# A graph kernel of two message-passing layers: compare tables made a step ahead, message sums behind the units, and table clearing in one transfer per lot

## The chip, the cores and the metric

The kernel runs on one core of a Trainium2 chip. Its time is the device time of one execution in microseconds (us); it is measured in several runs and given as their median. TensorE, VectorE (DVE), ScalarE (ACT), GpSimd (POOL) and SyncE (SP) each run their own queue of instructions and meet at semaphores. DMAs are issued by SP, ACT and GpSimd.

## The reference

A graph of N = 3,125 nodes with D = 128 features has E = 53,125 edges, sorted by `dst`; the list is symmetric (each edge stands in both directions, and each node has a loop).

```python
def layernorm(x): return (x - mean(x)) / sqrt(var(x) + 1e-5)

h = relu(layernorm(x))                                  # stage one
side = segment_sum(edge_weight[:, None] * h[dst], src)  # sum at the source node
x = x + (h + 3 * side) / 4

h = relu(layernorm(x))                                  # stage two
m = h[src] + edge_attr
ex = exp(m - segment_max(m, dst)[dst])
a = ex / segment_sum(ex, dst)[dst]
agg = segment_sum(m * a, dst)
out = x + relu(agg @ mlp_w.T + mlp_b) * scale + h
```

## The kernel before

**Groups and steps.** The edges are cut into G = 104 groups of 512 (four lanes of 128). Stage one takes one group in each of its steps 0 to 103, in a permuted order (`ORDER`), and has 12 more steps, 104 to 115, for the sums that are left. Since edges are sorted by `dst`, the target nodes of a group lie within a window of 64 rows of `h_table` (the normalized x in DRAM).

In step n
- TensorE spreads the group's relative targets over 64 partitions (`ps_mt`, L954), DVE compares them with the partition number, which gives the 0/1 matrix `here` (L1272, "mark"), and TensorE multiplies it with the window `hwin`, one matmul per lane (`ps_b`, L963, "messages");
- ScalarE scales the messages by the edge weight into one of 8 slots of `msg` (L759) and puts the source's number within its block beside them, so that a row has 132 columns;
- GpSimd issues four indirect DMAs (L674), which scatter the 512 rows into `sorted_table` in DRAM.

The places of the rows are found for four groups (a batch) at a time: in the first step of four TensorE spreads the blocks (L898) and DVE counts them (L1208, L1210), in the second L908 and L911 and DVE's L1217 to L1228 find the places, in the third TensorE turns them (L918) and DVE keeps them (L1234).

**Lots and units.** `sorted_table` has five lots, which hold the messages of steps 0 to 7, 8 to 47, 48 to 79, 80 to 95 and 96 to 103. A lot has, for each of the 25 blocks of source nodes, room for a fixed number of rows (`LOT_ROOM`), of which at least `LOT_LEAST` get written; the rest must be zero and is cleared by DMAs from `zeros`. Once the lot's scatters are done, its rows are read back in units: a unit is a DMA of up to 8 rows per partition into a ring of six buffers (L522), a table that compares each row's number with 0 to 124 (DVE L1245, into one of two buffers `picks`), and a sum by matmuls over rows and table (TensorE L937, into `ps_sum`). `add_side` (L1258) adds a chunk of four blocks to `xs`. The units of lots 0 to 3 are dealt out to the steps by `SPANS`: 16 to 22, 56 to 83, 88 to 107 and 108 to 113. Those of lot 4 come after the steps; their tables are made by GpSimd (L685), row by row. Then follow the second layer norm, `h2_table`, and stage two.

**Queues.** Each engine's order is the order of the code. SP issues, in its own loop over n, the window load of step n (from step 8 on once the messages of step n - 8 are summed), clears, the loads of units of step n - 4, and later the loads of `edge_attr`. The clears stand behind windows 2, 3, 4 and 5 (lots 1 to 4); lot 0's is issued before. DVE turns the edge lists to floats (`lists_to_float`) inside the first layer norm, behind its second chunk.

Of the kernel before, what the change touches and what calls it, by code (L numbers as in the profile page):

```python
# [40 lines left out]
P = 128  # L41
# [9 lines left out]
LOTS = ((1, 114, 2, 100), (5, 120, 8, 672), (4, 112, 7, 528), (2, 112, 4, 240), (1, 114, 2, 100))  # L51
RING = 6
RING_ROWS = 8
PICKS = 2
# [7 lines left out]
def gnn_kernel(nc, x, src, dst, edge_attr, edge_weight, mlp_w, mlp_b, scale, out):  # L62
# [37 lines left out]
    CLEARS = []  # L100
    for q in range(len(LOTS)):
        rows = LOT_ROOM[q] - LOT_LEAST[q]
        cuts = -(-rows // P)
        CLEARS.append([(LOT_LEAST[q] + rows * i // cuts, LOT_LEAST[q] + rows * (i + 1) // cuts)
                       for i in range(cuts)])
# [34 lines left out]
    def places(q, r0, r1):  # L140

        return bass.AP(sorted_table.tensor, (LOT_AT[q] + r0) * ROW,
                       [[ROW, r1 - r0], [LOT_ROOM[q] * ROW, NBLK], [1, ROW]])
# [8 lines left out]
    with ExitStack() as ctx:  # L152
# [103 lines left out]
        zeros = m[:, :, :, :].rearrange("p s j c -> p (s j c)")[:, 0:NBLK * ROW].rearrange("p (a c) -> p a c", c=ROW)  # L256
# [224 lines left out]
        def _(sp):  # L481
# [11 lines left out]
            sp.dma_start(h_table[N:N + WINDOW, :], zeros[0:WINDOW, 0, 0:D]).then_inc(pad_cleared, 16)  # L493
# [20 lines left out]
            def load_unit(u):  # L514
                q, c, some = UNITS[u]
                if u == FIRST_OF[q]:
                    for s in range(SLOTS):
                        sp.wait_ge(scattered[s], 16 * LANES * len(range(s, LOT_END[q], SLOTS)))
                    sp.wait_ge(cleared[q], 16 * len(CLEARS[q]))
# [6 lines left out]
            for n in range(STEPS + AHEAD):  # L526
# [10 lines left out]
                if n in range(2, 2 + LAST):  # L537
                    clear_lot(n - 1)
# [13 lines left out]
                if n in range(3 * SLOTS, 4 * SLOTS):  # L552
                    if n == 3 * SLOTS:
                        sp.wait_ge(pad_cleared, 16)
                        for q in range(len(LOTS)):
                            sp.wait_ge(cleared[q], 16 * len(CLEARS[q]))
# [57 lines left out]
        def _(pool):  # L614
# [52 lines left out]
            for n in range(G):  # L667
# [3 lines left out]
                if n == 0 or lot_of(n) != lot_of(n - 1):  # L671
                    pool.wait_ge(cleared[lot_of(n)], 16 * len(CLEARS[lot_of(n)]))
# [5 lines left out]
            for u in range(FIRST_OF[LAST], len(UNITS)):  # L678
# [202 lines left out]
        def _(pe):  # L881
# [4 lines left out]
            for t, bank, loaded, count_ in (  # L886
                    (w_g, ps_cap[:, 0, :], lists_loaded, 16 * 9), (low_f, ps_mt[:, 1, :], low_done, 1),
                    (src_f, ps_sum[:, 0, :], src_real, 1), (rel_f, ps_sum[:, 1, :], rel_done, 1)):
                pe.wait_ge(loaded, count_)
# [703 lines left out]
```

## Time and profile before

| | |
|---|---|
| runs | 1304.12, 1312.31, 1313.41 us; median 1312.31 |
| profiled execution | 1310.91 us, span 1309.2 us |
| mean granted TensorE clock | 0.797 |
| busy, share of the span | PE 75%, PEld 62%, DVE 56%, ACT 43%, POOL 66% |
| moved by DMA | 142.49 MB, mean 109 GB/s |

The span runs from the first to the last instruction of the profiled execution. PE is TensorE's matmuls and PEld its weight loads. The granted clock is a share of 2.4 GHz: 0.50 is 1.2 GHz. A number in brackets behind an instruction is how long its engine had been idle, and the arrow who ended it; "issue" means that it waited for nothing that the profile shows.

### The profile page before, as it was taken

To read this page: it belongs to the slowest core of one execution; us is meant where nothing else is said; L and a number is where in the kernel's file an instruction comes from. 1 tells how busy PE (TensorE), PEld (TensorE's weight loads), DVE (VectorE), ACT (ScalarE), POOL (GpSimd) and SP (SyncE) were. 2 spreads that over 40 slices of the span, in tenths; PEclk is the share of its full clock that TensorE was granted. 3 is DMA by queue.
4 is the path that set the end of the run, shared out by engine and by line. 5 is a ranking of instruction groups with operands and counts; after the bars stand their busy time and mean duration, and the time that the engine had idled before them with its cause. 6 is when DMAs were issued, how large, how long until landed. Compare 5 with 4: busy or idle time off the path is not lost.

```text
span 1309.2 us, 19334 instructions
## 1 busy us (share of the span) xinstructions
PE 979.6 (75%) x5311; PEld 807.4 (62%) x5311; DVE 728.4 (56%) x1105; ACT 565.1 (43%) x1760; POOL 858.9 (66%) x928
## 2 busy tenths in 40 slices
PE   2447789974778778887887367787877777877986
PEld 1335677753667667676777346666666666666765
DVE  7225335422333333433355467878787777878884
ACT  3113123322111111211110467777777777778774
POOL 5438767777776454574454677777777777777751
PEclk9999655555665665666698689999999999999897
DMA  7972421212534342333375233333333333334311
GB/s 191 234 175 88 141 91 61 65 62 81 148 107 125 84 102 82 99 118 104 119 197 168 61 85 105 105 108 100 108 100 108 102 108 100 108 101 108 99 49 51
DMA packets 104996, 142.49 MB, mean 109 GB/s; under 512 B 18999, under 2 KB 69325, under 8 KB 104929
## 3 DMA queue, kind: packets, MB, share of 16 engines
q1 hardware_dynamic: 77489, 85.57, 25.1%
q0 software_dynamic: 26624, 55.43, 14.5%
q10 hardware_dynamic: 816, 0.70, 0.2%
q8 instruction: 29, 0.48, 0.2%
q14 instruction: 38, 0.31, 0.1%
HBM read 95.38 MB, written 46.25 MB: 108 GB/s over the span
## 4 chain that ended last, share of the span: by engine, by line
POOL 36%; PE 34%; issue 18%; DVE 7%; ACT 2%; DMA 1%; ACTq 0%; SPq 0%; DVEq 0%; POOLq 0%
POOL msg L695 29%; PE ps_sum L937 15%; PE ps_b L963 10%; POOL sorted_table L674 5%; DVE bank L1245 4%; PE ps_mt L954 3%; PE ps_cap L918 3%; POOL bank L685 2%; DVE ps_cap L1208 1%; PE ps_cap L898 1%; ACT hs L723 1%; PE ps_cap L908 1%; PE ps_sum L1024 0%; DMA ring<-sorted_table 0%; DMA msg<-h_table,rows 0%
## 5 line engine op out<-in xcount | busy, mean ns | idle before, releaser
L674 POOL DMA_INDIRECT sorted_table<-msg,place_t x416 | 409.5, 984 | 245.5 <-ACT msg L759 129.4
L695 POOL DMA_INDIRECT msg<-h_table,rows x416 | 397.5, 956 | 137.8 <-issue 126.5
L759 ACT ACTIVATE msg<-ps_b,w_t 128x128 f32<-128x128 f32 x416 | 118.8, 368 | 452.6 <-PE ps_b L963 452.6
L937 PE MATMUL ps_sum<-ring,bank 112*125 112x128 f32 (+2 forms) x1150 | 220.5, 371 | 108.3 <-DVE bank L1245 95.9
L937 PEld LDWEIGHTS ps_sum<-ring,bank 112*125 112x125 f32 (+2 forms) x1150 | 206.8, 278 | 119.5 <-issue 114.3
L1024 PEld LDWEIGHTS ps_sum<-bank 128*128 128x128 f32 x1664 | 207.1, 196 | 55.2 <-issue 50.9
L963 PE MATMUL ps_b<-hwin,bank 64*128 64x128 f32 x832 | 191.6, 399 | 53.6 <-issue 36.7
L963 PEld LDWEIGHTS ps_b<-hwin,bank 64*128 64x128 f32 x832 | 164.1, 291 | 94.9 <-issue 90.4
L1024 PE MATMUL ps_sum<-bank 128*128 128x64 f32 x1664 | 201.6, 275 | 2.1 <-DVE bank L1383 2.1
L1272 DVE TENSOR_SCALAR bank<-ps_mt,part_col 64x512 f32<-64x512 f32 x104 | 76.8, 739 | 210.7 <-PE ps_mt L954 210.6
L1376 DVE TENSOR_TENSOR_SCAN bank<-ps_cap,bank 128x511 f32<-128x511 f32 x104 | 133.2, 1281 | 3.7
L1372 DVE TENSOR_TENSOR_SCAN bank<-ps_cap,bank 128x512 f32<-128x512 f32 x104 | 132.7, 1276 | 0.4
L1399 DVE TENSOR_TENSOR m<-m,msg 128x512 f32<-128x512 f32 x104 | 72.6, 698 | 102.7 <-DMA msg<-h_table,rows 102.5
L1002 PE MATMUL ps_cap<-cap_g,identb 104*128 104x512 bf16 x104 | 41.7, 401 | 104.7 <-DVE bank L1376 104.7
L1012 PE MATMUL ps_b<-m,minus 128*128 128x512 f32 x208 | 112.4, 623 | 0.0
L782 ACT ACTIVATE far<-iota_w,rel_minus 128x64 f32<-128x64 f32 x416 | 110.6, 340 | 0.0
L1002 PEld LDWEIGHTS ps_cap<-cap_g,identb 104*128 (+1 forms) x104 | 10.1, 97 | 127.7 <-issue 102.6
L1245 DVE TENSOR_TENSOR bank<-ps_mt,ring 112x875 f32<-112x875 f32 (+4 forms) x70 | 78.1, 1123 | 18.8 <-PE ps_sum L937 9.8
L775 ACT COPY bank<-ps_mt 128x512 f32<-128x512 f32 x104 | 61.1, 587 | 61.9 <-PE ps_mt L1034 61.6
L1034 PE MATMUL ps_mt<-ident,m 128*128 128x128 f32 x416 | 64.6, 279 | 17.1 <-DVE m L1399 17.1
L1383 DVE TENSOR_TENSOR bank<-m,ps_b 128x512 f32<-128x512 f32 x104 | 69.2, 666 | 6.9 <-ACT ps_b L822 6.6
L1010 PEld LDWEIGHTS ps_b<-ident,bank 128*128 128x128 f32 x416 | 66.9, 204 | 4.0 <-issue 1.9
(153 smaller groups left out, 1007.1 us busy)
## 6 DMA issues: line engine op xcount, KB each, us to landing
m<-in_edge_attr_dram SPq DMA_DIRECT2D x103, 256.0 KB
ring<-sorted_table SPq DMA_DIRECT2D x25, 495.0 KB
ring<-sorted_table SPq DMA_DIRECT2D x25, 404.2 KB
sorted_table<-msg,place_t POOLq DMA_INDIRECT x416, 2.5
msg<-h_table,rows POOLq DMA_INDIRECT x416
sorted_table<-m SPq DMA_DIRECT2D x4, 1650.0 KB, 13.2
ring<-sorted_table SPq DMA_DIRECT2D x12, 470.2 KB
ring<-sorted_table SPq DMA_DIRECT2D x12, 462.0 KB
```

The lines of the kernel that those rows point to most:

```text
L674: nc.gpsimd.indirect_dma_start(sorted_table[:, :], bass.IndirectOffsetOnAxis(ap=place_t[:, n, j:j + 1], axis=0), msg[:, s, j, :], None).th ...
L695: nc.gpsimd.indirect_dma_start(gathered[:, g % LANDING, j, :], None, h2_table[:, :], bass.IndirectOffsetOnAxis(ap=rows[:, g, j:j + 1], axi ...
L759: copied = nc.scalar.activation(msg[:, s, j, 0:D], ps_b[:, b, j, :], ACT.Copy, scale=w_t[:, g, j:j + 1])
L782: nc.scalar.activation(far[:, j, :], iota_w[:, :], ACT.Abs, bias=rel_minus[:, bass.ds(g, 1), j:j + 1].rearrange("p a j -> p (a j)")) \
L937: mm = pe.matmul(ps_sum[0:NP_, k % 2, at:at + D], picks[0:of, t, i * wide + r, :], ring[0:of, u % RING, i * wide + r, 0:D], start=(r == 0) ...
L963: mm = pe.matmul(ps_b[:, b, j, :], here[:, b, j, :], hwin[:, s, :], start=True, stop=True)
L1012: pe.matmul(ps_b[:, b, :, :].rearrange("p j c -> p (j c)"), minus[:, :], m[:, (k - 2) % SLOTS, :, :].rearrange("p j c -> p (j c)"), start= ...
L1024: mm = pe.matmul(ps_sum[:, b, q * WINDOW:(q + 1) * WINDOW], ec[:, b, q, j, :], oh[:, b, j, :], start=(j == 0), stop=(j == LANES - 1))
L1245: nc.vector.tensor_tensor(picks[0:of, u % PICKS, 0:wide, :], nodes[0:of, :].rearrange("p (a n) -> p a n", a=1) .to_broadcast([of, wide, NP_]),
L1272: nc.vector.tensor_scalar(here[:, n % 2, :, :], ps_mt[0:WINDOW, 0, :].rearrange("p (e j) -> p j e", j=LANES), part_col[0:WINDOW, 0:1], Non ...
L1372: nc.vector.tensor_tensor_scan(now, ps_cap[:, 0, :], mt[:, b, :], before, ALU.min, ALU.max).then_inc(scan_done, 1)
L1376: nc.vector.tensor_tensor_scan(back, ps_cap[:, 0, GROUP - 1:0:-1], back, mx[:, c, GROUP - 1:GROUP], ALU.min, ALU.max) \
```

## The change

1. The third buffer of `picks`, and `pick_unit` of step n + 1 in DVE's step n. Of lot 4's units DVE makes every other table.
2. TensorE's step n is now: spread, the batch's matmul, the units, and last the messages of step n; before, the messages of step n - 1 stood behind the spread.
3. One transfer clears a lot: 32 partitions, each with the zeros of 4 to 9 neighbouring rows, for 25 blocks. The clears of lots 2, 3 and 4 stand behind windows 12, 16 and 20. Lot 3's `LOT_LEAST` is 224 instead of 240, so that its rest divides by 32.
4. The list work stands behind the layer norm. `rows` and `rel_minus` are turned in steps 2 to 5.

```diff
-LOTS = ((1, 114, 2, 100), (5, 120, 8, 672), (4, 112, 7, 528), (2, 112, 4, 240), (1, 114, 2, 100))
+LOTS = ((1, 114, 2, 100), (5, 120, 8, 672), (4, 112, 7, 528), (2, 112, 4, 224), (1, 114, 2, 100))
-PICKS = 2
+PICKS = 3
+CLEARERS = 32
...
+    def spare_places(q):
+
+        return bass.AP(sorted_table.tensor, (LOT_AT[q] + LOT_LEAST[q]) * ROW,
+                       [[CLEAR_ROWS[q] * ROW, CLEARERS], [LOT_ROOM[q] * ROW, NBLK], [1, CLEAR_ROWS[q] * ROW]])
...
             def clear_lot(q):
-                for r0, r1 in CLEARS[q]:
-                    sp.dma_start(places(q, r0, r1), zeros[0:r1 - r0, :, :]).then_inc(cleared[q], 16)
+                sp.dma_start(spare_places(q), zeros[0:CLEARERS, 0:CLEAR_ROWS[q] * ROW]
+                             .rearrange("p (a c) -> p a c", a=1).to_broadcast([CLEARERS, NBLK, CLEAR_ROWS[q] * ROW])) \
+                  .then_inc(cleared[q], 16)
...
+            CLEAR_STEPS = (2, 12, 16, 20)
...
-                if n in range(2, 2 + LAST):
-                    clear_lot(n - 1)
+                if n in CLEAR_STEPS:
+                    clear_lot(1 + CLEAR_STEPS.index(n))
...
-            for u in range(FIRST_OF[LAST], len(UNITS)):
+            for u in range(FIRST_OF[LAST] + 1, len(UNITS), 2):
...
             for n in range(STEPS):
-                if n < G:
-                    g = ORDER[n]
-                    if n >= 1:
-                        pe.wait_ge(here_done, n)
-                    pe.matmul(ps_mt[0:WINDOW, 0, :], identb[0:G, g:g + 1].to_broadcast([G, WINDOW]), near_g[:, :],
-                              start=True, stop=True).then_inc(near_spread, 1)
-                if 1 <= n <= G:
-                    b, s = (n - 1) % 2, (n - 1) % SLOTS
+                if 1 <= n < G:
                     pe.wait_ge(here_done, n)
...
+                    spread_near(n)
...
                 for u in units_at(n):
                     sum_unit(u)
+                if n < G:
+                    b, s = n % 2, n % SLOTS
+                    pe.wait_ge(here_done, n + 1)
+                    pe.wait_ge(win_loaded[s], (n // SLOTS + 1) * 16)
+                    if n >= 2:
+                        pe.wait_ge(msg_ready, n - 1)
...
-                for u in units_at(n):
+                for u in units_at(n + 1):
                     pick_unit(u)
...
+            pick_unit(FIRST_OF[LAST])
             for c, ch in enumerate(CHUNKS):
+                if c % 2 == 0 and c + 2 < NCH:
+                    pick_unit(FIRST_OF[LAST] + c + 2)
                 add_side(LAST, c)
```

**TensorE, three steps with units of lot 1.** Before: L954 is the spread, L963 the messages, L918, L898 and the like the batch's matmuls, L937 the unit.

```order
L963 MATMUL ps_b<-hwin,bank 128x128 x4
L918 MATMUL ps_cap<-batch_of,bank 128x4 x4
L937 MATMUL ps_sum<-ring,bank 125x128 x8
L954 MATMUL ps_mt<-near_g,identb 64x512
L963 MATMUL ps_b<-hwin,bank 128x128 x4
L937 MATMUL ps_sum<-ring,bank 125x128 x8
L954 MATMUL ps_mt<-near_g,identb 64x512
L963 MATMUL ps_b<-hwin,bank 128x128 x4
L898 MATMUL ps_cap<-block_g,batches 100x512
L937 MATMUL ps_sum<-ring,bank 125x128 x8
```

Now, with L945 the spread, L989 the messages, L916 and L896 the batch's, L938 the unit:

```order
L945 MATMUL ps_mt<-near_g,identb 64x512
L916 MATMUL ps_cap<-batch_of,bank 128x4 x4
L938 MATMUL ps_sum<-ring,bank 125x128 x8
L989 MATMUL ps_b<-hwin,bank 128x128 x4
L945 MATMUL ps_mt<-near_g,identb 64x512
L938 MATMUL ps_sum<-ring,bank 125x128 x8
L989 MATMUL ps_b<-hwin,bank 128x128 x4
L945 MATMUL ps_mt<-near_g,identb 64x512
L896 MATMUL ps_cap<-block_g,batches 100x512
L938 MATMUL ps_sum<-ring,bank 125x128 x8
```

The messages have moved from between spread and unit to behind the unit, and are those of the same step.

**SP, the first window loads.** Before, from window 2 on (rows between the DMAs read the window's start from `base_row`; they are left out):

```order
L535 DMA hwin<-h_table 64x128
L497 DMA sorted_table<-m 96x25x132 x3
...
L535 DMA hwin<-h_table 64x128
L497 DMA sorted_table<-m 128x25x132 x2
...
L535 DMA hwin<-h_table 64x128
L497 DMA sorted_table<-m 104x25x132 x2
```

Now:

```order
L535 DMA hwin<-h_table 64x128
L494 DMA sorted_table<-m 32x25x1188
...
L535 DMA hwin<-h_table 64x128
...
L535 DMA hwin<-h_table 64x128
...
L535 DMA hwin<-h_table 64x128
```

Lot 1's clear is one DMA in the same place; those behind windows 3 and 4 are gone from here.

## Rows read from the trace of the kernel before

**Rows 1.** Groups by line: busy us, mean ns of one; idle before, who ended it

```profile
L674 POOL DMA_INDIRECT sorted_table<-msg,place_t x416 | 409.5, 984 | 245.5 <-ACT msg L759 129.4
...
L1272 DVE TENSOR_SCALAR bank<-ps_mt,part_col 64x512 f32<-64x512 f32 x104 | 76.8, 739 | 210.7 <-PE ps_mt L954 210.6
```

**Rows 2.** Timeline of GpSimd in stage one: start us, duration us

```profile
36.95 1.22 POOL L674 DMA_INDIRECT sorted_table<-msg,place_t  x1 [13.33 <-ACT msg L759]
...
57.02 0.96 POOL L674 DMA_INDIRECT sorted_table<-msg,place_t  x1 [4.92 <-ACT msg L759]
...
73.16 0.96 POOL L674 DMA_INDIRECT sorted_table<-msg,place_t  x1 [11.39 <-ACT msg L759]
...
88.24 0.96 POOL L674 DMA_INDIRECT sorted_table<-msg,place_t  x1 [10.33 <-ACT msg L759]
...
104.89 7.24 POOL L674 DMA_INDIRECT sorted_table<-msg,place_t  x1 [0.30 <-DVE place_t L1234]
...
320.39 0.96 POOL L674 DMA_INDIRECT sorted_table<-msg,place_t  x1 [0.30 <-issue]
...
677.65 0.96 POOL L674 DMA_INDIRECT sorted_table<-msg,place_t  x1 [0.30 <-issue]
```

**Rows 3.** Busy us by stretch (instructions); last: clock, DMA share, GB/s

```profile
320.39:678.61 358.22, 280.15 (x1301) 242.47 (x1302) 126.78 (x185) 60.54 (x246) 215.11 (x224) 0.62 0.42 115
...
745.05:1309.20 564.15, 435.32 (x2876) 350.72 (x2876) 432.04 (x552) 411.81 (x1169) 403.00 (x421) 0.95 0.35 96
32.00:64.00 32.00, 14.83 (x51) 10.67 (x51) 9.17 (x14) 5.32 (x24) 15.63 (x16) 1.00 1.15 233
680.00:690.00 10.00, 9.34 (x83) 8.98 (x82) 7.90 (x9) 0.00 (x0) 0.00 (x0) 1.00 0.93 263
```

The busy times are those of PE, PEld, DVE, ACT and POOL.

**Rows 4.** Timeline of the start: list work, clears, messages of step 3

```profile
10.17 1.36 DVE L1147 CAST src_f<-src_g 104x512 f32<-104x512 int32 x1 [2.76 <-DMA w_g<-in_edge_weight_dram]
...
29.66 11.09 SPq L497 DMA_DIRECT2D sorted_table<-m  x3
...
53.52 2.04 PE L963 MATMUL ps_b<-hwin,bank 64*128 64x128 f32 x8 [9.65 <-issue]
```

**Rows 5.** Timeline of TensorE, units of lot 1 (a record is a half matmul)

```profile
360.01 3.19 PE L937 MATMUL ps_sum<-ring,bank 120*125 120x128 f32 x16 [3.29 <-DVE bank L1245]
...
367.73 3.50 PE L937 MATMUL ps_sum<-ring,bank 120*125 120x128 f32 x16 [2.30 <-DVE bank L1245]
...
372.58 2.03 PE L918 MATMUL ps_cap<-batch_of,bank 100*128 100x4 f32 x8
...
376.07 3.75 PE L937 MATMUL ps_sum<-ring,bank 120*125 120x128 f32 x16 [1.47 <-DVE bank L1245]
...
382.42 3.75 PE L937 MATMUL ps_sum<-ring,bank 120*125 120x128 f32 x16
...
499.01 1.40 PE L937 MATMUL ps_sum<-ring,bank 120*125 120x128 f32 x5 [1.47 <-DVE bank L1245]
...
534.67 1.61 PE L937 MATMUL ps_sum<-ring,bank 120*125 120x128 f32 x6 [1.47 <-DVE bank L1245]
```

**Rows 6.** Timeline of TensorE, spreads of steps 57 and 88, last units

```profile
331.52 0.64 PE L954 MATMUL ps_mt<-near_g,identb 104*64 104x512 bf16 x1
...
550.83 0.63 PE L954 MATMUL ps_mt<-near_g,identb 104*64 104x512 bf16 x1
...
666.03 1.76 PE L937 MATMUL ps_sum<-ring,bank 112*125 112x128 f32 x14 [0.82 <-DVE bank L1245]
...
668.81 3.32 PE L937 MATMUL ps_sum<-ring,bank 112*125 112x128 f32 x28
```

**Rows 7.** Timeline of the end of stage one, GpSimd and DVE

```profile
704.86 28.91 POOL L685 TENSOR_SCALAR bank<-iota_n,ring 114x125 f32<-114x125 f32 x50 [26.26 <-PE ps_sum L937]
...
738.58 0.29 DVE L1258 SCALAR_TENSOR_TENSOR xs<-ps_sum,xs 125x128 f32<-125x128 f32 x1
```

More of the change, by code:

```diff
@@ L98, in lot_of @@
         return next(q for q in range(len(LOTS)) if n < LOT_END[q])
[L100 to L105, printed above, removed]
+    CLEAR_ROWS = [(LOT_ROOM[q] - LOT_LEAST[q]) // CLEARERS for q in range(len(LOTS))]
+    assert all(LOT_LEAST[q] + CLEARERS * CLEAR_ROWS[q] == LOT_ROOM[q] for q in range(len(LOTS)))
+    ZEROS = max(CLEAR_ROWS) * ROW
     UNITS = [(q, c, ch[i:i + RING_ROWS // LOT_ROWS[q]]) for q in range(len(LOTS)) for c, ch in enumerate(CHUNKS)
@@ L929, in sum_unit @@
                 pe.wait_ge(ring_loaded[u % RING], 16 * (u // RING + 1))
-                if q < LAST:
-                    pe.wait_ge(picked, u + 1)
+                after = u - FIRST_OF[LAST]
+                if after > 0 and after % 2 == 1:
+                    pe.wait_ge(last_picked, (after + 1) // 2)
                 else:
-                    pe.wait_ge(last_picked, u - FIRST_OF[LAST] + 1)
+                    pe.wait_ge(picked, u + 1 - max(after, 0) // 2)
                 for i, a in enumerate(some):
@@ L939, in sum_unit, with spread_near @@
                 mm.then_inc(unit_summed, 1)
-            pe.wait_ge(blocks_told, 3)
-            pe.wait_ge(marks_made, 5 + 2 * BATCH)
-            pe.wait_ge(lists_ready, 4)
+            def spread_near(n):
+                g = ORDER[n]
+                pe.matmul(ps_mt[0:WINDOW, 0, :], identb[0:G, g:g + 1].to_broadcast([G, WINDOW]), near_g[:, :],
+                          start=True, stop=True).then_inc(near_spread, 1)
+            pe.wait_ge(near_done, 1)
+            spread_near(0)
+            pe.wait_ge(marks_made, 5 + 2 * BATCH)
+            pe.wait_ge(blocks_told, 3)
+            spread_blocks(0)
+            pe.wait_ge(lists_loaded, 16 * 9)
+            turn_list(w_g, ps_sum[:, 0, :])
+            pe.wait_ge(low_done, 1)
+            turn_list(low_f, ps_sum[:, 1, :])
             pe.wait_ge(base_ready, 1)
-            spread_blocks(0)
             sum_base(0)
             sum_places(0)
-            pe.wait_ge(near_done, 1)
             for n in range(STEPS):
-                if n < G:
-                    g = ORDER[n]
-                    if n >= 1:
-                        pe.wait_ge(here_done, n)
-                    pe.matmul(ps_mt[0:WINDOW, 0, :], identb[0:G, g:g + 1].to_broadcast([G, WINDOW]), near_g[:, :],
-                              start=True, stop=True).then_inc(near_spread, 1)
-                if 1 <= n <= G:
-                    b, s = (n - 1) % 2, (n - 1) % SLOTS
-                    pe.wait_ge(here_done, n)
-                    pe.wait_ge(win_loaded[s], ((n - 1) // SLOTS + 1) * 16)
-                    if n >= 3:
-                        pe.wait_ge(msg_ready, n - 2)
-                    for j in range(LANES):
-                        mm = pe.matmul(ps_b[:, b, j, :], here[:, b, j, :], hwin[:, s, :], start=True, stop=True)
-                    mm.then_inc(msg_summed, 1)
+                if 1 <= n < G:
+                    pe.wait_ge(here_done, n)
+                    spread_near(n)
+                if n == 2:
+                    pe.wait_ge(src_real, 1)
+                    pe.wait_ge(lists_ready, 1)
+                    turn_list(src_f, ps_sum[:, 0, :])
+                if n == 4:
+                    pe.wait_ge(rel_done, 1)
+                    pe.wait_ge(lists_ready, 2)
+                    turn_list(rel_f, ps_sum[:, 1, :])
                 t = n // BATCH + 1
@@ L974, in _ @@
                     sum_unit(u)
+                if n < G:
[4 more added lines that the diff above has]
+                        pe.wait_ge(msg_ready, n - 1)
+                    for j in range(LANES):
+                        mm = pe.matmul(ps_b[:, b, j, :], here[:, b, j, :], hwin[:, s, :], start=True, stop=True)
+                    mm.then_inc(msg_summed, 1)
                 if n == G:
```

110 lines of the change are left out of this document (54 added, 56 removed).

## The prediction, made before the changed kernel ran

> **What bounds the kernel now.** I read the groups of instructions first. GpSimd's 416 scattering DMAs stand on top: 0.96 us each and 0.30 between two, so a step of four takes 5.06 us and 104 steps 526 us. Stage one lasts from the first to the end of the last of them, 36.95 to 678.6, which is 641.7 us [rows 1, 2]. So GpSimd is the floor of stage one and misses it by 115 us; the group says for what: 129.4 us until ScalarE's message was there. The stretches put the rest in place: in stage two (from 745.05) GpSimd is busy 403.0 of 564.2 us, again with some 0.95 of every 1.25 us, and nothing of the diff lies in it, so its 564.2 us stay [rows 3].
>
> Where stage one waits, GpSimd's own rows tell [rows 2]: 4.92, 11.39 and 10.33 us ahead of steps 3, 4 and 5; then it is unbroken but for a few long issues and some 5 us at steps 21 and 22, until the row at 320.39 (step 48). From there TensorE sets the pace: steps 48 to 103 take 358.2 us where 56 x 5.06 = 283 would do.
>
> **Part 1, clearing.** The SP queue holds the three clears of lot 1, 288 rows x 25 blocks x 528 B = 3.80 MB, ahead of the load of window 3; they are issued from 29.66, and TensorE starts step 3's messages at 53.52, when the window is there [rows 4]. The clears of lots 2, 3 and 4 stand ahead of windows 4, 5 and 6 in the same way: the 11.39 and 10.33 us. The change leaves lot 1 where it was (behind window 2) and puts the others behind windows 12, 16 and 20. From step 8 on SP is eight steps ahead of TensorE, so a window behind lot 2's 3.38 MB has some 28 us or more, and at the 233 GB/s of the full queues [rows 3] 3.38 MB take 14.5. So the stalls at steps 4 and 5 go, less the usual gap of 0.30: 11.09 + 10.03 = **21.1 us**. The cover is that lead; without it each clear costs its 7 to 15 us again. Lot 4's clear now stands right ahead of the first ring load; that may cost 3 us at step 16, inside ScalarE's lead over GpSimd.
>
> Lot 1's clear stays on the path, in a form (32 partitions, runs of 4,752 B) that isn't in the trace. Bounds: 23.9 us for clear and window as now; 8 us less if it goes as the loads with long runs do (263 GB/s at a share of 0.93 [rows 3], so 280: 3.80 MB in 14), of which GpSimd, busy with steps 0 to 2, can use 4.6; 15 us more at half of the present rate. I take 23, near the row. The list work behind the layer norm brings the first windows forward: DVE waited 2.76 us for the lists in the middle of it [rows 4] and then worked on them for some 4. Nothing to 7 us of that may reach the SP queue, which also has 14 issues in 11.4 us to make; I take 2.5. Step 3 then starts at 29.66 - 2.5 + 23 + 3.5 = 53.6 instead of 57.02: **3.4 us**. GpSimd's first scatter comes some 4 us earlier, which is worth nothing while step 3 waits for its window.
>
> GpSimd's issue of 7.24 us at 104.89 [rows 2] falls together with DVE's large memset of step 10, and both stay. Steps 16 to 22 (the seven units of lot 0) lose a wait of TensorE each, and the 4.9 us of stall there become about 4: **0.9 us**. Up to step 48: 21.1 + 3.4 + 0.9 = **25 us**.
>
> The Trainium skill, "SBUF — State Buffer", section "Door 1: The DMA port swizzle", says that partitions 0 to 31 reach eight of the sixteen ports and were measured at 189 GB/s; an estimate from that page is 20 us for 3.80 MB, by which a shorter clear is not to be had and the sum stays as it is, while by the loads' row it would be 1 to 4 us lower.
>
> **Part 2, compare tables a step ahead.** In a step with a unit TensorE did the spread, the messages of the step before, the batch's matmul, then waited for DVE's table, then summed. The wait depends on what DVE does first: 3.29 us where it counts blocks, 2.30 where it finds places, 1.47 where it keeps them, none in the fourth [rows 5]: 7.06 us in four steps. Now DVE makes the tables of step n + 1 in step n and has TensorE's whole step for it: its mark of 0.74 us [rows 1], a count or place of 1 to 2 us, a table of 1.2. What the tables can wait for instead is the ring load, asked for three steps ahead, and the unit three before, long summed.
>
> Lot 1 has 24 units behind its first, six of each kind: 6 x 7.06 = **42.4 us**. Lot 2's tables are an eighth smaller: 6.7 us in four steps, three times, and three times 0.8 at the end, **23 us** with the fractions; 2 us for fourth steps at full clock and for the count behind step 103.
>
> Against it: the messages of step n now follow the mark of step n, so in a step without a unit nothing covers its 0.74 us: +0.8 us with the semaphore. In steps 24 to 55 GpSimd is slower anyway (5.06 against under 4) and hides that; the seven such steps between 331.52 and 550.83 pay: **-5 us**. Sum **62 us**.
>
> Is it on the path? TensorE came from GpSimd's step 48 at 320.39 to the end of step 103's messages at 668.81 [rows 2, 6] in 348 us; without the waits it needs 286, and GpSimd alone needs 278 to come to step 103. So the gain can be had, and nearly nothing beyond it.
>
> **Part 3, the end of stage one.** From 704.86 GpSimd makes the 50 tables of lot 4 in 28.91 us, TensorE and DVE go after it, the last chunk is added at 738.58 [rows 7], and the first gather goes at 745.05. Now GpSimd makes 24, DVE the rest in four instructions, and the third buffer lets GpSimd start before lot 3 ends. 26 tables fewer are 15 us; but then DVE, with adds, statistics and tables for seven chunks, is the later one. I take **12 us** (bounds 8, if TensorE sums at half clock, and 15).
>
> **Sum.** 25 + 62 + 12 = 99, and 1 for the join between them: 100 us. The profiled execution took 1310.91, 1.7 above its span of 1309.2; the median of the runs is 1.4 above that. So the span is 1209 and the forecast **1211 us**.
>
> **The clock** is what this hangs on most. From the row of step 48 on its mean was 0.62 [rows 3], a mixture of 1.2 and 2.4 GHz. At 1.2 GHz, 0.234 us per matmul record, four unit steps took 534.67 - 499.01 = 35.7 us [rows 5], 8.9 a step; the mean over 331.52 to 550.83 [rows 6] is (219.3 - 7 x 3) / 24 = 8.3. My sum keeps this 0.6 us a step.
>
> **Rivals.**
> (a) 1.2 GHz throughout. A step is then (35.7 - 7.06) / 4 = 7.15 us instead of 6.5: 44 x 0.65 = 29 us, and 8 at the end: 1248. For: the batch matmuls, 2.03 us for four columns each [rows 5], now lie between spread and unit. Against: the waits of TensorE, behind which the clock fell, go.
> (b) More of 2.4 GHz. A step of TensorE's falls below GpSimd's 5.06, GpSimd is the bound to the last scatter and TensorE is ahead of it at the end: 28 us less, 1183. For: at 666.03, with 0.82 us of waiting ahead, a unit of 14 took 1.76 us [rows 6]. The Trainium skill, "TensorE: Matmul & The Clock Gate", section "HAM oscillation — how this bites in real kernels", has waits between bursts as what lowers the clock; by that rule it is this case. Against, and why I don't take it: units run at either level beside the same waits, 3.19 us behind 3.29 of waiting and 3.75 behind 1.47 [rows 5], and near 666 there are no batch matmuls any more.
> (c) The change doesn't do what it says: DVE is held by a ring load, and its marks and tables come late again. The 62 us don't come: 1273. Against: a load has two full steps of TensorE, over 10 us.
> (d) The clears run at half rate: 15 us at step 3 and 5 at step 16: 1231.
 From three down it decides. Against: 32 divides evenly over sixteen.
>
> **How the numbers follow.** The forecast with its own spread, 1196 to 1228: 0.57. (a) 0.16, (b) 0.10, (d) 0.08, (c) 0.04, (e) 0.02, and 0.03 for losses that use up the gain. The range takes in (a) and (d) and reaches down to (b), where part of its chance lies: 1186 to 1253. A measurement here tells 1% from no change. Faster by over 1% is 0.95, less 0.02 for what isn't thought of: 0.93; within 1% 0.04; slower 0.03.
>
> **What would show it.** GpSimd's waits ahead of steps 4 and 5 are gone, the one ahead of step 3 is between 0 and 5 us; step 48 starts near 295; TensorE has no idle time ahead of units that DVE's table ends; the last scatter ends near 586 and the first gather goes near 643. It is wrong if GpSimd waits tens of us at step 3, if TensorE's idle time moves from the units to the messages, or if the mean clock from step 48 on leaves 0.55 to 0.75.

## The result, and the profile after

The changed kernel takes **1182.0 us** (median of 4 runs, 1179.9 to 1183.9), the kernel before beside it 1312.9 (1304.1 to 1317.5): a ratio of 0.901 with a 95% interval of 0.896 to 0.906. The forecast was 1211 and its range went down to 1186: the gain of 131 us is some 29 larger than forecast, and the time lies 4 us below the range.

The groups of the profile after, busy us, mean ns of one, then idle time before them and who ended it (L938 is the unit, L1266 the mark):

```profile
L674 POOL DMA_INDIRECT sorted_table<-msg,place_t x416 | 407.5, 980 | 147.8 <-issue 122.6 <-ACT msg L759 24.3 <-DVE place_t L1231 0.9
...
L938 PE MATMUL ps_sum<-ring,bank 112*125 112x128 f32 (+2 forms) x1150 | 181.1, 326 | 53.9 <-DVE bank L1244 35.3 <-DVE xs L1257 11.3 <-POOL bank L685 7.3
...
L1266 DVE TENSOR_SCALAR bank<-ps_mt,part_col 64x512 f32<-64x512 f32 x104 | 77.2, 742 | 202.2 <-PE ps_mt L945 202.2
```

GpSimd waited 129.4 us for ScalarE's messages [rows 1]; now it is 24.3. Its timeline, start and duration, answers to [rows 2]:

```profile
32.24 1.22 POOL L674 DMA_INDIRECT sorted_table<-msg,place_t  x1 [13.05 <-ACT msg L759]
...
55.85 0.96 POOL L674 DMA_INDIRECT sorted_table<-msg,place_t  x1 [8.51 <-ACT msg L759]
...
64.68 4.06 POOL L674 DMA_INDIRECT sorted_table<-msg,place_t  x1 [0.30 <-issue]
...
81.67 6.38 POOL L674 DMA_INDIRECT sorted_table<-msg,place_t  x1 [0.30 <-issue]
...
292.02 0.96 POOL L674 DMA_INDIRECT sorted_table<-msg,place_t  x1 [0.30 <-issue]
...
573.59 0.95 POOL L674 DMA_INDIRECT sorted_table<-msg,place_t  x1 [0.30 <-issue]
```

Behind the first scatter one wait is left, 8.5 us ahead of step 3 (55.85). From there to the last scatter none is over 0.32 us. Step 48 starts at 292.02 and the last scatter ends at 574.54: 282.5 us for 56 steps, GpSimd's floor. The stretches, with the columns of [rows 3]:

```profile
292.02:574.54 282.52, 251.58 (x1449) 221.22 (x1449) 142.84 (x204) 61.12 (x246) 214.50 (x224) 0.76 0.59 162
574.54:616.55 42.01, 23.76 (x174) 22.20 (x174) 26.24 (x91) 13.49 (x34) 13.90 (x25) 0.83 0.36 113
616.55:1182.10 565.55, 438.01 (x2876) 352.49 (x2876) 432.22 (x552) 411.48 (x1169) 401.79 (x421) 0.94 0.35 96
```

The 127.1 us between the two spans divide at three marks: 28.4 up to step 48 (320.39 to 292.02), 75.7 from there to the last scatter (358.2 to 282.5), 24.4 from the last scatter to the first gather (66.4 to 42.0), and stage two is 1.4 longer. The prediction's terms were 25, 62 and 12.

The middle term is read from TensorE. One stretch of each kernel, from the spread of step 57 to that of step 88; first the kernel before (its ends are in [rows 6]), then the changed one:

```profile
331.52:550.83 219.31, 175.04 (x766) 150.12 (x765) 76.03 (x108) 36.98 (x150) 129.46 (x135) 0.60 0.38 102
```

```profile
305.04:447.95 142.91, 139.97 (x765) 120.83 (x764) 73.67 (x107) 37.41 (x149) 108.44 (x114) 0.75 0.51 137
```

The same instructions in 76.4 us less: idle time went from 44.3 us to 2.9, which is **41.3** and was forecast as 42.4; and busy time went from 175.0 to 140.0, **35.1** us, as the granted clock rose from 0.60 to 0.75. The timeline shows both levels, with no wait ahead of any unit (L945 spread, L938 unit, L989 messages), where [rows 5] had up to 3.29 us:

```profile
305.04 0.63 PE L945 MATMUL ps_mt<-near_g,identb 104*64 104x512 bf16 x1
...
306.29 3.75 PE L938 MATMUL ps_sum<-ring,bank 120*125 120x128 f32 x16
309.98 2.07 PE L989 MATMUL ps_b<-hwin,bank 64*128 64x128 f32 x8
...
340.35 0.40 PE L945 MATMUL ps_mt<-near_g,identb 104*64 104x512 bf16 x1
340.68 2.01 PE L938 MATMUL ps_sum<-ring,bank 120*125 120x128 f32 x16
342.62 1.16 PE L989 MATMUL ps_b<-hwin,bank 64*128 64x128 f32 x8
```

In lot 1's 28 steps with a unit 20 spreads take 0.40 us and 8 take 0.63; before it was 9 and 19. Of those 8, the first five (steps 56 to 60) carry on at the slow clock in which lot 1 begins. The other three stand behind steps 66 and 74, where the clock falls with no wait. Step 66 (L916 is four matmuls of four columns each, the batch's):

```profile
349.55 0.40 PE L945 MATMUL ps_mt<-near_g,identb 104*64 104x512 bf16 x1
349.88 2.03 PE L916 MATMUL ps_cap<-batch_of,bank 100*128 100x4 f32 x8
351.77 3.76 PE L938 MATMUL ps_sum<-ring,bank 120*125 120x128 f32 x16
355.45 2.07 PE L989 MATMUL ps_b<-hwin,bank 64*128 64x128 f32 x8
```

From step 61 to 102 the changed kernel comes to L916 nine times with its spread at 0.40 us. Six times (steps 66, 74, 78, 82, 90 and 94) what follows it is slow, three times (62, 70 and 98) it isn't.

At the start (answering to [rows 4]) lot 1's clear is issued 1.3 us earlier and step 3's messages begin at 52.36 instead of 53.52:

```profile
28.36 0.58 SPq L494 DMA_DIRECT2D sorted_table<-m  x1
...
52.36 2.04 PE L989 MATMUL ps_b<-hwin,bank 64*128 64x128 f32 x8 [12.41 <-issue]
```

The end of stage one, [rows 7]: GpSimd makes three times 8 tables, and the last scatter (574.54) finds TensorE, which spread step 103 at 535.28, in lot 3:

```profile
586.02 4.65 POOL L685 TENSOR_SCALAR bank<-iota_n,ring 114x125 f32<-114x125 f32 x8 [11.47 <-PE ps_sum L938]
592.61 4.62 POOL L685 TENSOR_SCALAR bank<-iota_n,ring 114x125 f32<-114x125 f32 x8 [1.94 <-DMA ring<-sorted_table]
600.29 4.62 POOL L685 TENSOR_SCALAR bank<-iota_n,ring 114x125 f32<-114x125 f32 x8 [3.06 <-DMA ring<-sorted_table]
616.55 1.84 POOL L695 DMA_INDIRECT msg<-h_table,rows  x1 [11.64 <-DMA h_table<-hs]
```

### The profile page after: what moved, and what is told of

It is laid out like the page before. It is cut to its first block, busy times and chain, and to the rows that moved or that the text cites. A ratio compares the mean times of both kernels' runs of the same rounds, so it can differ in the third digit from the quotient of the medians.

```text
span 1182.1 us, 19309 instructions
## 1 busy us (share of the span) xinstructions
PE 925.1 (78%) x5311; PEld 760.2 (64%) x5311; DVE 730.5 (62%) x1109; ACT 565.3 (48%) x1760; POOL 838.6 (71%) x902
## 4 chain that ended last, share of the span: by engine, by line
POOL 46%; PE 26%; issue 17%; DMA 5%; DVE 3%; ACT 2%; SPq 0%; ACTq 0%; POOLq 0%; DVEq 0%
POOL msg L695 32%; POOL sorted_table L674 13%; PE ps_sum L938 12%; PE ps_b L989 7%; DMA ring<-sorted_table 3%; PE ps_cap L916 2%; PE ps_mt L945 2%; DMA sorted_table<-msg,place_t 1%; ACT hs L723 1%; POOL bank L685 1%; PE ps_sum L1040 1%; DVE bank L1266 1%; DVE bank L1244 1%; DMA xs<-in_x_dram 0%; DMA msg<-h_table,rows 0%
## 5 line engine op out<-in xcount | busy, mean ns | idle before, releaser
L938 PE MATMUL ps_sum<-ring,bank 112*125 112x128 f32 (+2 forms) x1150 | 181.1, 326 | 53.9 <-DVE bank L1244 35.3
L989 PE MATMUL ps_b<-hwin,bank 64*128 64x128 f32 x832 | 181.4, 383 | 45.5 <-DVE bank L1266 17.1
L938 PEld LDWEIGHTS ps_sum<-ring,bank 112*125 112x125 f32 (+2 forms) x1150 | 170.8, 235 | 62.3 <-issue 49.1
L1266 DVE TENSOR_SCALAR bank<-ps_mt,part_col 64x512 f32<-64x512 f32 x104 | 77.2, 742 | 202.2 <-PE ps_mt L945 202.2
L989 PEld LDWEIGHTS ps_b<-hwin,bank 64*128 64x128 f32 x832 | 154.9, 276 | 68.1 <-DVE bank L1266 32.0
L1244 DVE TENSOR_TENSOR bank<-ps_mt,ring 112x875 f32<-112x875 f32 (+4 forms) x74 | 82.0, 1117 | 62.6 <-DMA ring<-sorted_table 43.4
L753 ACT COPY msg<-low_t 128x4 f32<-128x4 f32 x104 | 21.6, 208 | 112.2 <-DMA sorted_table<-msg,place_t 112.2
```

What stands on the lines that cost most here:

```text
L938: mm = pe.matmul(ps_sum[0:NP_, k % 2, at:at + D], picks[0:of, t, i * wide + r, :], ring[0:of, u % RING, i * wide + r, 0:D], start=(r == 0) ...
L989: mm = pe.matmul(ps_b[:, b, j, :], here[:, b, j, :], hwin[:, s, :], start=True, stop=True)
L1244: nc.vector.tensor_tensor(picks[0:of, u % PICKS, 0:wide, :], nodes[0:of, :].rearrange("p (a n) -> p a n", a=1) .to_broadcast([of, wide, NP_]),
L1266: nc.vector.tensor_scalar(here[:, n % 2, :, :], ps_mt[0:WINDOW, 0, :].rearrange("p (e j) -> p j e", j=LANES), part_col[0:WINDOW, 0:1], Non ...
```

## The experiments

Each is timed against the kernel before on the same chip; where a time stands against the changed kernel, that is 1182.0 from its own runs, and I take under 3 us as no difference. The intervals of the ratios are 4 to 7 us to either side, so what is said of 5 us or less leans on the marks in the traces. "After" is the changed kernel.

**own_step: after, the tables in their own step again.**

```diff
-                for u in units_at(n + 1):
+                for u in units_at(n):
                     pick_unit(u)
```

> The changed kernel, but DVE makes a unit's table in the unit's own step again. My theory (the waits for the tables cost their own length and also the 2.4 GHz clock, and with both gone GpSimd is the bound to the last scatter): the waits come back, 5 us rather than 3.3 in a counting step since the messages no longer lie ahead of the unit, rows at 1.2 GHz are the rule again, TensorE sets the pace from step 56 on, and the time is near 1285 us (1265 to 1310). Rival (it is the new order of messages and units that let TensorE run ahead): only the 62 us of waits come back, 1244, and most spreads of lot 1's steps still take 0.40 us.

Measured: 1323.0 us, ratio 1.007 (1.003 to 1.011): 0.7% slower than the kernel before, 38 us above my expectation and 13 above its range. The waits are back, and their clock:

```profile
347.09 3.75 PE L938 MATMUL ps_sum<-ring,bank 120*125 120x128 f32 x16 [3.59 <-DVE bank L1244]
...
356.47 3.75 PE L938 MATMUL ps_sum<-ring,bank 120*125 120x128 f32 x16 [2.30 <-DVE bank L1244]
...
366.21 3.74 PE L938 MATMUL ps_sum<-ring,bank 120*125 120x128 f32 x16 [1.47 <-DVE bank L1244]
...
405.70 3.75 PE L938 MATMUL ps_sum<-ring,bank 120*125 120x128 f32 x16 [2.03 <-DVE bank L1244]
```

All in all TensorE waited 128.3 us for DVE's tables (95.9 before); the clock from step 48 to the last scatter was 0.60, and that stretch took 389 us. One loop index is worth 141 us here: without it the rest of the change, the clears included, is no faster than the kernel before. The unit now meets its table with no messages in between: the counting step waits 3.59 us where [rows 5] had 3.29, and the fourth step, which waited for nothing in most batches before, waits 2.03 (the last row).

**old_order: after, but messages between spread and unit as before.**

```diff
 (in TensorE's loop, right behind spread_near(n))
+                if 1 <= n <= G:
+                    b, s = (n - 1) % 2, (n - 1) % SLOTS
 ...
 (and the messages of step n behind units_at(n) removed)
```

> The changed kernel, with tables a step ahead and three buffers, but the messages of a step between the spread and the unit of the next, as in the kernel before. My theory: the order itself is worth nothing, as long as no wait for a table stands in TensorE's queue: 1182, within 6, GpSimd without a wait from step 3 on. Rival (the order made the difference): TensorE falls behind GpSimd in lot 1 again and the time is over 1205.

Measured: 1183.1, ratio 0.902 (0.898 to 0.907), last scatter at 574.61. The order is worth nothing once no table is waited for. The 5 us that the prediction took off for it aren't there either: they'd be TensorE's, whose messages were ready some 25 us or more ahead of GpSimd's scatters from step 48 on.

**before_fill: the kernel before, with work in place of idle time.**

```diff
                 if q < LAST:
+                    at = (some[0] - CHUNKS[c][0]) * D
+                    for _ in range((8, 6, 4, 0)[UNIT_STEP[u] % BATCH]):
+                        pe.matmul(ps_sum[0:NP_, k % 2, at:at + D], ident[:, 0:NP_], ident[:, :], start=True, stop=True)
                     pe.wait_ge(picked, u + 1)
```

> The kernel before with nothing taken away: ahead of each wait for a table TensorE does 8, 6, 4 or 0 matmuls more (by the step's place in its batch), of the unit's own kind and into the columns that the unit then starts anew. If the idle time in front of a unit is what loses the clock, the waits stay about as long but most spreads in lots 1 and 2 take 0.40 us in place of 0.63, and more work takes less time: 1262 us (1240 to 1290). If the clock doesn't hang on that idle time, the added matmuls only cost: 1313 to 1335.

Measured: **1260.2**, ratio 0.962 (0.957 to 0.967), 50 us faster with matmuls added and nothing removed. 26 of lot 1's 28 spreads take 0.40 us. Its timeline of TensorE, L933 the added work, L940 the unit, and the stretch from step 48 to the last scatter (clock 0.91; before 0.62, [rows 3]):

```profile
368.89 0.42 PE L898 MATMUL ps_cap<-block_g,batches 104*100 104x512 bf16 x1
369.15 1.91 PE L933 MATMUL ps_sum<-ident 128*125 128x128 f32 x16
372.51 2.01 PE L940 MATMUL ps_sum<-ring,bank 120*125 120x128 f32 x16 [1.45 <-DVE bank L1248]
```

```profile
314.60:609.12 294.52, 258.61 (x1764) 230.44 (x1765) 125.23 (x184) 60.28 (x246) 214.48 (x224) 0.91 0.51 139
```

DVE's work ahead of a table is what it was. The unit behind it is faster: 2.01 us instead of 3.19 to 3.75 [rows 5]. This is the run that shows the clock as a cause by itself. The stretch behind the last scatter grew from 66.4 to 81.2 us, which takes back 15 of the 69 us by which that scatter came earlier; the reason isn't shown. The Trainium skill, "TensorE: Matmul & The Clock Gate", section "HAM oscillation — how this bites in real kernels", tells of a kernel whose waits between bursts of matmuls, longer ones than these, throw the engine back to the slow clock each time. The direction agrees here, 0.62 against 0.91, with waits of 1.47 to 3.29 us.

It doesn't show that the idle time alone sets the clock. From the spread of step 57 to that of step 88 this kernel idles more than the changed one, 21.2 us against 2.9, and its clock is higher, 0.93 against 0.75:

```profile
326.11:495.38 169.27, 148.12 (x982) 129.43 (x981) 76.01 (x108) 36.77 (x150) 128.41 (x135) 0.93 0.49 131
```

What TensorE does between the waits counts too, and no run here takes the two apart.

**clears_only and old_clears: part 1 alone, and everything but part 1.** The first is the kernel before with the change's clears; the second is after with the clears of before, several transfers a lot, behind windows 2 to 5.

```diff
 (old_clears, against after)
-                if n in CLEAR_STEPS:
-                    clear_lot(1 + CLEAR_STEPS.index(n))
+                if n in range(2, 2 + LAST):
+                    clear_lot(n - 1)
```

> The kernel before with the clearing of the change alone: one transfer a lot from 32 partitions, behind windows 2, 12, 16 and 20. By the prediction's part 1 without its list work: the waits ahead of steps 4 and 5 go, 21 us, and step 3's stays within 2.5 us of what it was, so 1291 (1286 to 1295), and nothing changes from step 48 on. By the changed kernel's row of step 48 it is up to 28 us, 1285. Rival: in the old step, where TensorE is the pace from step 48 on, the earlier start is given back there: over 1300.

> The changed kernel with the clears of the kernel before, in many transfers behind windows 2 to 5. In the kernel before, the new clears alone gave 16 us of the 20 that stood at step 48, since TensorE set the pace behind it. If GpSimd is the bound all the way in the changed kernel, the waits ahead of steps 3, 4 and 5 come off in full: 20 to 24 us, 1203 to 1207, with no other wait up to the last scatter. If TensorE's lead takes some of it up, 1190 to 1200.

Measured: 1294.4 (ratio 0.986, 0.980 to 0.992), 16 us won; and 1202.2 (0.917, 0.913 to 0.921), 20 us lost. GpSimd in old_clears waits as in [rows 2]:

```profile
54.30 0.95 POOL L674 DMA_INDIRECT sorted_table<-msg,place_t  x1 [6.57 <-ACT msg L759]
...
70.96 0.95 POOL L674 DMA_INDIRECT sorted_table<-msg,place_t  x1 [11.92 <-ACT msg L759]
...
85.58 0.96 POOL L674 DMA_INDIRECT sorted_table<-msg,place_t  x1 [9.88 <-ACT msg L759]
```

and has no other wait up to its last scatter, which ends 20.3 us later than after's. In clears_only step 48 was 20.2 us earlier and the last scatter 15.9: where TensorE sets the pace, 4 of the 20 are given back, where GpSimd does, none. The other 8.3 of the 28.4 us up to step 48 are in old_clears as well: 2.7 at step 3 (54.30 against 57.02), from the earlier start, and 5.6 behind step 5, of which 4.9 are the waits of 3.80 and 1.65 us at steps 21 and 22, gone but for the usual gap.

**pool_tables: after, with all tables of lot 4 on GpSimd.**

```diff
-            for u in range(FIRST_OF[LAST] + 1, len(UNITS), 2):
+            for u in range(FIRST_OF[LAST], len(UNITS)):
 ...
-            pick_unit(FIRST_OF[LAST])
```

> The changed kernel, with all 50 tables of lot 4 on GpSimd as in the kernel before, in three buffers. It prices the third part of the prediction, which had 12 us with bounds of 8 and 15: 50 tables of 0.58 us are 29 us behind 586.0, where GpSimd starts now, and end near 617 to 622 in place of 605, so 1194 us (1190 to 1197). If the end of stage one is set by TensorE at half its clock or by the ring loads, it costs under 4 us, 1186.

Measured: 1189.3, ratio 0.907 (0.904 to 0.910): the split tables are worth **7 us**, a little under the prediction's lower bound of 8; the first gather goes at 622.55. The third buffer, kept here, did not do what the prediction says of it: GpSimd's first table starts 0.7 us ahead of the end of lot 3's last sum in both kernels (704.86 and 705.54 before, 586.02 and 586.70 after).

**hold_end: after, with TensorE's lead taken away for the last steps.**

```diff
             for n in range(STEPS):
+                if 96 <= n < G:
+                    pe.wait_ge(scattered[(n - 2) % SLOTS], 16 * LANES * ((n - 2) // SLOTS + 1))
```

> The changed kernel with one wait added: from step 96 on TensorE begins step n only when the scatters of step n - 2 have landed, so that its lead of 31 us at the last scatter is cut to about 8, as in the kernel before. The last scatter should not move (574.5, within 3). Theory (18 of the 24 us won between last scatter and first gather are that lead): the stretch of 42 us grows to 58 to 70 and the time is 1198 to 1210. Rival (lot 4's ring loads set that stretch, the lead is worth nothing): 1181 to 1186.

Measured: 1226.3, ratio 0.936 (0.932 to 0.940). The last scatter moved, against my expectation, by 17 us (the hold itself made GpSimd wait at steps 96 to 102), so the time says little; the stretch behind it says what was asked:

```profile
590.37 0.96 POOL L674 DMA_INDIRECT sorted_table<-msg,place_t  x1 [0.31 <-issue]
...
660.01 1.83 POOL L695 DMA_INDIRECT msg<-h_table,rows  x1 [12.60 <-DMA h_table<-hs]
```

68.7 us from the last scatter's end to the first gather against 42.0. Its lead is worth 27 us at the end of stage one, enough for the 17 that part 3 doesn't explain. It is more than enough: the lead at step 103, from the end of its messages to its first scatter, was 31.3 us in after, 5.0 in the kernel before and 2.8 here, below my 8, and 27 and the tables' 7 are more than the 24 that came. The two overlap, and how the 24 divide between them isn't shown.

**adds_first: after, the chunk's add ahead of the next step's tables.** In lot 3 after's TensorE takes 5.3 to 7.4 us a chunk (before 4.0): it waits for DVE's add, which stands behind a table that waits for TensorE's unit. Two chunks of after:

```profile
560.44 5.42 PE L938 MATMUL ps_sum<-ring,bank 112*125 112x128 f32 x32 [1.96 <-DVE xs L1257]
567.82 5.42 PE L938 MATMUL ps_sum<-ring,bank 112*125 112x128 f32 x32 [1.96 <-DVE xs L1257]
```

```diff
+                for q in range(LAST):
+                    for c in range(NCH):
+                        if chunk_end(q, c) + 1 == n:
+                            add_side(q, c)
                 for u in units_at(n + 1):
                     pick_unit(u)
 (and the same four lines removed behind it)
```

> The changed kernel, with DVE adding the chunk whose units ended a step earlier ahead of the tables for the next step, no longer behind them. My theory: in lot 3 a table waits for TensorE's last unit and the add behind it keeps TensorE from the next chunk, so a chunk takes 7.4 us instead of 4.0 and lot 3 ends 12 us behind the last scatter. With the add first the 1.96 us of waiting per chunk go, lot 3 ends near 577, lot 4 starts some 9 us earlier, near 579: 1173 us (1171 to 1177). Rival (lot 4 is held by its own ring loads and by DVE's adds and statistics): under 3 us, 1180 to 1184.

Measured: 1182.8, ratio 0.903 (0.900 to 0.905): the rival. Lot 3 ended at 566.4, 20 us earlier, and TensorE then waited for lot 4's first ring load. Those come 3.4 us apart, at a DMA share of 0.41 (second last column):

```profile
582.44 3.75 PE L938 MATMUL ps_sum<-ring,bank 114*125 114x128 f32 x16 [16.00 <-DVE bank L1244]
```

```profile
584.00:592.00 8.00, 4.79 (x23) 4.52 (x22) 3.05 (x10) 0.30 (x1) 5.18 (x9) 0.50 0.41 140
```

**clear7, adds_clear7, clear96: step 3's wait.** The first puts lot 1's clear behind window 7, the second adds the edit above to it, the third keeps the place and takes the clear from 96 partitions of three rows.

```diff
-            CLEAR_STEPS = (2, 12, 16, 20)
+            CLEAR_STEPS = (7, 12, 16, 20)
```

> The changed kernel, with the clear of lot 1 behind window 7 instead of window 2. Lot 1's first scatter is step 8's, at 89.6. My theory: GpSimd's 8.5 us ahead of step 3 go, nothing else waits, and since GpSimd is the bound to the last scatter they come off the whole: 1174 (1172 to 1177). Rival 1 (the wait only moves to step 8, whose window now stands behind the clear): 1180 to 1184. Rival 2 (the start is worth nothing at the end, as TensorE and not GpSimd sets the last scatter): 1182, with the last scatter at 574.

> Both edits together, the add ahead of the tables and lot 1's clear behind window 7. If they lie in different stretches of the path their gains add: 1165 (1162 to 1170). If lot 3's units and the last scatter then hide each other, at least one of them shows less: 1170 to 1175.

> The changed kernel with lot 1's clear, still one transfer behind window 2, taken from 96 partitions of three rows each instead of 32 of nine. At 32 it went at 189 GB/s with a DMA share of 0.90 and landed 22 us after its issue. If the 32 partitions are what limits it (eight ports of sixteen), 3.80 MB at 233 GB/s are 16.3 us, step 3's wait of 8.5 us becomes 3 to 4, and the time 1177. If the writes of the table set the rate, or the shorter runs of 1,584 bytes take the gain back, the wait stays at 8 to 9 us and the time at 1182.

Measured: 1176.9 (0.897, 0.894 to 0.901), 1175.7 (0.899, 0.895 to 0.902), 1180.7 (0.901, 0.898 to 0.905). clear7's step 3 starts at 47.67 with no wait and the last scatter ends 8.7 us earlier (565.83); the first gather goes 6.0 earlier (610.6), and 5 reach the time: the stretch between them grew to 44.8. The add gives nothing here either (566.5 and 611.1). In clear96 the wait is 4.9 us instead of 8.5, and the queues move 259 to 297 GB/s between 28 and 40 us where 32 partitions had 147 to 203. The time's 1.3 us are not to be told from none. The Trainium skill, "SBUF — State Buffer", section "Door 1: The DMA port swizzle", has 189 GB/s for a transfer of 1 MiB from partitions 0 to 31, and says that these reach eight of sixteen ports and that those from 64 on reach the other eight. Partitions 0 to 95 have both, and the trace agrees.

**last128, last128_act, both128_act: lots on 128 partitions, the memset on ScalarE.** Each holds the edits of the one ahead of it and stands on adds_clear7.

```diff
-LOTS = (... (2, 112, 4, 224), (1, 114, 2, 100))
+LOTS = (... (2, 112, 4, 224), (1, 128, 2, 96))
 ...
-                    nc.vector.memset(acc_t[:, :, :], 0.0).then_inc(acc_zero, 1)
+                    nc.scalar.copy(bank[:, 0:2 * COLS], zero_col[:, 0:1].to_broadcast([P, 2 * COLS])) \
+                      .then_inc(acc_zero, 1)
```

> The kernel with the add first and lot 1's clear behind window 7, and lot 4 laid on 128 partitions of two rows instead of 114 (256 rows a block, 96 of them the least that is filled; the rest is cleared). With the add first, lot 3 ended 7.6 us ahead of the last scatter, and lot 4's ring loads came 3.4 us apart at a DMA share of 0.41, as of six or seven of the sixteen engines. Theory: 114 partitions go to six engines, 128 to sixteen. Then a load takes near 2 us, the first lands 2 us earlier, GpSimd's tables follow each other and the first gather goes some 7 us earlier: 1169 (1166 to 1172). Rival (the loads are slow because of their short runs of 1,056 bytes, not of the partitions): the share stays near 0.41 and a load takes over 3.4: 1176 or more.

> last128 with the clearing of the 6,378 columns moved from DVE to ScalarE, behind its messages of step 10. The scattering DMA that GpSimd issues while DVE's memset runs takes 6.38 us instead of 0.96. Theory: DVE's instruction holds GpSimd's issue, ScalarE's doesn't, and ScalarE is 16 us ahead there: 5.4 us less to the last scatter, 1164. Rival (any write of that size holds it, or ScalarE's 6 us cost its lead): 1169 or more.

> last128_act with lot 0 on 128 partitions as well. Its seven ring loads fall into steps 16 to 22, where GpSimd waited at most 0.7 us in the kernel with the add first and the early clear. So 0 to 1 us less than last128_act; a larger clear of lot 0 ahead of window 0 may cost up to 3 us at the first scatter. Nothing measurable is expected between the two.

Measured: 1171.7 (0.895, 0.891 to 0.899), 1173.1 (0.895, 0.891 to 0.899), 1169.9 (0.894, 0.889 to 0.898). In last128 the ring loads of lot 4 move 340 GB/s:

```profile
576.00:584.00 8.00, 5.01 (x28) 4.83 (x29) 4.34 (x11) 0.30 (x1) 6.11 (x11) 0.68 1.02 340
```

and the last scatter and the first gather lie 32.7 us apart instead of 44.6. In last128_act the long issue at step 7 is gone, no scatter takes over 1 us there, but the time stays, for GpSimd now waits at step 16 (the traced execution, 1178.8 us, is the slowest of its seven):

```profile
116.98 3.74 PE L941 MATMUL ps_sum<-ring,bank 114*125 114x128 f32 x16 [26.64 <-DVE bank L1247]
```

```profile
124.18 0.96 POOL L674 DMA_INDIRECT sorted_table<-msg,place_t  x1 [8.84 <-ACT msg L759]
```

Lot 0's first table needs a ring load that stands behind lot 4's clear. In after TensorE waited there too, 9.8 us, but its messages of step 16 were ready at 121.6 and GpSimd came to them at 130.0, so that it never noticed. What GpSimd gains ahead of step 16 beyond those 8 us is spent there. last128 already waits 6.4 us at steps 16 to 18, behind a larger clear of lot 4, which took 4.5 of its 11.9.

**wide_clears: both128_act with clears from 80 to 128 partitions, placed closer.**

```diff
+    BY = (80, 96, 128, 112, 80)
-    CLEAR_ROWS = [(LOT_ROOM[q] - LOT_LEAST[q]) // CLEARERS for q in range(len(LOTS))]
+    CLEAR_ROWS = [(LOT_ROOM[q] - LOT_LEAST[q]) // BY[q] for q in range(len(LOTS))]
 ...
-            CLEAR_STEPS = (7, 12, 16, 20)
+            CLEAR_STEPS = (7, 10, 14, 18)
```

> The version with both small lots on 128 partitions, the memset on ScalarE and the add first, with the clears taken from 80, 96, 128, 112 and 80 partitions instead of 32 (shorter runs, the same bytes) and placed behind windows 7, 10, 14 and 18. Since lot 1's clear and the memset left GpSimd's path it waits 7 to 9 us at step 16: TensorE's first unit waits there for a ring load that stands behind the last clear (DMA share 0.98 from 40 to 100 us). From 96 partitions lot 1's clear went at 259 to 297 GB/s where 32 gave 196 to 236. Theory: the clears end some 12 us earlier, the wait at step 16 goes, and the last scatter ends 8 us earlier: 1162 (1158 to 1166). Rival (the bytes in front of the ring load are too many at any rate, or a clear now holds windows 8 to 14): 1168 or more.

Measured: **1160.5** (1159.6 to 1164.9), ratio 0.886 (0.883 to 0.888), as expected, 21.5 us faster than the changed kernel. From 40 to 100 us the queues move 269 GB/s (last128_act 229), no scatter behind the first waits over 0.6 us, and the last one ends at 560.43. The partitions and the places of the clears were changed together, so their shares aren't known.

## Why the prediction missed

- **What bounds the kernel: right.** GpSimd's floor of 5.06 us a step holds word for word, 282.5 us for 56 steps; stage two kept its length within 1.4 us.
- **Part 1: the waits right, the sum 3 us short by two misses in opposite directions.** 25 us to step 48 were forecast and 28.4 came. The waits ahead of steps 4 and 5 went. Step 3 starts at 55.85, not 53.6, and its wait is 8.5 us, not 0 to 5: lot 1's clear is issued 1.3 us earlier, not 2.5, and its window was there 24.0 us later, where I took 23. That is 1.2 us where the term had 3.4. Against it, the rest up to step 48 gave 6.1 where the term had 0.9: I let the stalls at steps 21 and 22 shrink by one, and they went (4.9), and the issues are 1.2 us shorter in all.
- **Part 2: the waits right, the clock wrong. This is the step that failed.** The idle time in lot 1 fell by 41.3 us where the term said 42.4. But "My sum keeps this 0.6 us a step", that is, the mixture of clocks of before, failed: the mixture went to 0.75, worth 35 us in lot 1 alone. With it falls "and nearly nothing beyond it": TensorE no longer took part in setting the last scatter, and it ended at 574.5 instead of 586. (The terms themselves put it at 678.6 - 25 - 62 = 591.6; the 586 of the signs doesn't follow from them.)
- **Part 3: the split of the tables right, 12 us were 7; the third buffer gave nothing, and the rest of the stretch was missed.** The prediction added this part to a last scatter that finds TensorE at its heels. With 31 us of lead the stretch lost 24 us; hold_end shows that the lead is large enough for the other 17, though not that it carried exactly these.
- **The sum.** The median's 1.4 us over the profiled execution are named and not added: the working gives 1212, not 1211.
- **The rivals.** What happened is rival (b), at 1182 to its 1183. That the numbers meet is in part luck: its 28 us are given without a split, and the 3 us of part 1 aren't in them. I gave it 0.10, on two arguments. The first misread the rows: 3.19 us is not the fast level, at which a unit of 16 takes 2.0. The rows beside those of [rows 5] say so, fast ahead of the wait of 3.29 us (L898 takes 0.42 us at 2.4 GHz and 0.67 at 1.2) and slow behind the unit:

```profile
356.30 0.42 PE L898 MATMUL ps_cap<-block_g,batches 104*100 104x512 bf16 x1
...
363.12 0.63 PE L954 MATMUL ps_mt<-near_g,identb 104*64 104x512 bf16 x1
```

From step 57 to 82 of the kernel before, 18 units have 1.46 us or more of waiting ahead of them, and each takes 3.19 us or more; the one behind 0.95 us takes 1.98. That was there to be read. The second argument, that no batch matmuls lay near 666.03, was no reason against (b) as a whole: before_fill has them and runs at 0.91. The range should have had all of (b) in it.

- **(a), (c), (d), (e) did not come.** The changed kernel has the batch matmuls of (a) between spread and unit, and its mean clock rose. But (a)'s reason isn't refuted: six of the clock's falls in the changed kernel stand right behind those of four columns.

What stays open: TensorE still runs 8 of lot 1's 28 unit steps at 1.2 GHz with no wait in them. Three of them lie behind a fall of the clock that came right behind L916; that L916 is the cause isn't shown, as no run takes it away. Why the first five stay slow these runs don't say.

## What to carry to other kernels

Price a wait of TensorE at its length plus the clock: here 41 us of idle time in a stretch carried 35 us of slower matmuls, and a few filling matmuls ahead of the same waits gave 50 us with no other edit. Look at the single rows on both sides of a wait, and not at the mean clock alone. When one of two engines that share the pace is freed, work out what its lead is worth at the next barrier (here up to 27 us), and what first stops the other (here a load behind a clear, at step 16, which took the gain of one later edit and part of another's). Read a transfer's number of partitions beside its bytes.

## What the runs showed of the hardware

- **114 partitions load slowly.** A ring load of 114 partitions went at a DMA share of 0.41 and 140 GB/s, one of 128 at 1.02 and 340. The Trainium skill, "DMA: Bandwidth & Descriptors", section "Why a DMA increments its semaphore by 16 and not by 1", says that a transfer uses the largest number of engines up to 16 that divides the outer sizes of both its sides: by that six for 114 and sixteen for 128. 0.41 of 16 is 6.6, and the trace agrees.
- **DVE's instruction holds GpSimd's issue.** Beside DVE's memset of 5.37 us a scatter's issue took 6.38 us, beside its add of 3.49 us (at 64.42) 4.06; with the same columns written by ScalarE in 5.52 us every issue took 0.96. The Trainium skill, "SBUF — State Buffer", section "A bandwidth-pool intuition that's wrong", tells of such a lock for DVE's two-port instructions. Its section "Who interferes with whom" excepts instructions with at most one input from SBUF outside those modes; whether this memset ran in one the trace doesn't show, but it locked.
- **The granted clock reads 0.97 or more up to 120 us** in every one of these traces, while the changed kernel's spreads take 0.63 us up to the one at 128.50 and its messages 2.07, the durations at 1.2 GHz. A row's duration is the surer sign.
